# Key one-hots on two engines, a transposed pick buffer, one bias product and eleven gathered tiles in two chunks, in a graph network on one core

## The chip, the cores and the metric

The kernel runs on one core of one Trainium2 chip. The metric is the device time of one execution in microseconds (us), the median of several executions. Engines are named as in the profile: PE (matmuls), DVE (VectorE), ACT (ScalarE), POOL (GpSimd) and SP (SyncE, which here only starts DMAs).

## The reference, cut to what matters

A graph of 3125 nodes with 16 features, and 103125 edges sorted by their target node. Two graph convolutions come first; then an edge network with two rounds of a GRU, which is where the change lies:

```python
w = relu(edgefeats @ fnet_w1 + fnet_b1) @ fnet_w2 + fnet_b2      # one 16x16 matrix for each edge
W = w.reshape(-1, 16, 16)
for _ in range(2):
    xj = hx[edge_src]                                   # the source node's features
    m = einsum('ei,eio->eo', xj, W)                     # message of each edge
    agg = segment_sum(m, edge_dst, n_nodes) * inv_deg[:, None]
    hx = gru_cell(agg, hx, w_ih, w_hh, b_ih, b_hh)
```

Layer norms follow both halves.

## The kernel before, in words

Edges lie in tiles of 128 (one edge on each partition). The first stage (phase DEG) makes the edge network's hidden layer and the adjacency; two phases (GCN1, GCN2) are the convolutions. The two GRU rounds (phases GRU1 and GRU2, `g` = 0 and 1) each go through 58 chunks (`CHUNKS`) of 14 tiles (`CH`). Within a chunk:

- **The source features.** The first `POOL_T[s]` tiles of a chunk (`s` is the chunk's parity; 6 in both kinds) are gathered by POOL with an indirect DMA each (`gather`, L422 to L431), from indices that DVE copies (`take_idx`, L676). The other 8 are picked by PE: the keys of these 8 x 128 edges are loaded as a row broadcast to all partitions (`load_keys`, L353), DVE turns them into two one-hot matrices of 1024 columns (`make_key_hot`, L681: `key_hot[s][:, 0:1024]` for keys below 128 and `[:, 1024:2048]` for those from 128 on, one `is_equal` each), and PE multiplies each tile's one-hots by the node table, split into three bf16 parts (`pick`, L1009: six matmuls for a tile of at most 208 columns, 48 for a chunk). A pair of tiles fills one PSUM bank of the four in `pick_bank`, with 13 candidates (`LOWS`) of 16 features for each edge.
- **The choice among 13.** `pick_low` (L703) on DVE multiplies each pair by a mask (L715, 416 elements, from PSUM into `picked`) and then sums over the 13 candidates with one reduction (L720, 1664 elements into 128). `picked` is laid out `[tile, candidate, feature]`: the multiplication writes it in order, and the reduction reads it with a step of 16 elements (64 bytes).
- **The messages.** `widen` (L735, L741) multiplies the chunk's features by a window of 6 possible target nodes for each tile; ACT copies the window into SBUF and into PSUM bank 1 for it (`copy_window`, L463). On PE `window_sums` (L1023) multiplies them with the hidden layer (56 products, L1034) and sums the features themselves (14 products, L1039), into bank 0; ACT copies 360 columns of that bank out (`copy_sums`, L474). `slot_sums` (L1044) multiplies by the second weight matrix (4 products of 84 columns, L1049) and adds the bias (4 products of 24 or 18 columns, L1054: tile `j`'s sums lie in partition quarter `j % 4`, columns `TW + j // 4 * 6`, so each quarter has its own product). `turn_slots` (L1058) and `place_slots` (L1065) put the result in node order, and DVE adds it up (`add_placed`, L669).

The order is written out by hand. On PE a step for chunk `c` (L1114) is `place_slots(c - 3)`, `pick(c + 1)`, `turn_slots(c - 2)`, `window_sums(c)`, `slot_sums(c - 1)`. On DVE (L825) it is `make_key_hot(c + 2)`, `add_placed(c - 3)`, `take_idx(c + 3)`, `widen(c)`, `make_place(c - 1)`, in round 0 also `make_low(c + 1)` and `make_window(c + 1)` (L693, L699), then `pick_low(c + 1)`. On ACT (L508) it is `copy_slots(c - 2)`, `copy_sums(c)`, `copy_window(c + 1)`, `copy_msg(c - 1)`. SP starts the key row and the hidden rows of chunk `c + 2` (L391), each in one of four slots. POOL goes through the gathers with no other work. `pick(c + 1)` waits, pair by pair, until `pick_low(c)` has read the bank (L1013); `widen` waits for the gathers, the reduction and the window (L736 to L740).

Between the rounds the engines go through the GRU's gates one after another: PE's gate products (L1158), DVE, ACT's sigmoid (L530) and tanh (L532).

Of the kernel before, what the change touches and what calls it, by code (L numbers as in the profile page):

```python
# [6 lines left out]
P = 128  # L7
# [16 lines left out]

POOL_T = (6, 6)
PE_MAX = CH - min(POOL_T)
# [14 lines left out]
TW = CH * QW  # L41
XC = -(-CH // 4) * WIN
XW = CH * WIN * FEAT
# [6 lines left out]
def gnn_kernel(nc, x_in, xg_in, src_in, src_flat, dst_in, first_in, edge_t, w1_in, b1_in, gw1_in, gb1_in, gw2_in, gb2_in,  # L50
# [5 lines left out]
    with ctx:  # L56
# [20 lines left out]
        hidden_ring = [carve(CW) for s in range(4)]  # L77
        key_row = [carve(EC // 2).bitcast(f16) for s in range(4)]
        key_hot = [carve(KEYS * EC // 2).bitcast(bf16) for s in range(2)]
        picked = carve(PE_MAX * FEAT * LOWS).rearrange("p (j b f) -> p j b f", f=FEAT, b=LOWS)  # L80
        xsrc_rows = [carve((CH + 1) * FEAT) for s in range(4)]
# [3 lines left out]
        window = [carve(SLOTS) for s in range(2)]  # L85
        sums_sb = [carve(TW + XC) for s in range(2)]
        msg_sb = [carve(SLOTS) for s in range(2)]
# [60 lines left out]
        w2q = sb("w2q", [P, 4, HIDDEN])  # L148
        b2_rows = sb("b2_rows", [P, 4, HIDDEN])
        fold = sb("fold", [P, FEAT])  # L150
# [24 lines left out]
        mlp_bank, base_bank, xw_bank, count_bank = bank[4:6], bank[4:6], bank[6], bank[7]  # L175
        sum_bank, window_bank, slot_bank, place_bank, pick_bank = *bank[0:4], bank[4:8]

# [47 lines left out]
        gathered = [[sem(f"gathered{g}_{s}") for s in range(4)] for g in range(2)]  # L225
        key_row_in = [sem(f"key_row_in{s}") for s in range(4)]
        key_hot_ready = sem("key_hot_ready")
        hidden_in = [sem(f"hidden_in{s}") for s in range(4)]
        pick_done = sem("pick_done")
# [84 lines left out]
        def _(sp):  # L314
# [4 lines left out]
                     (slot_matrix, slot_in), (turned[:, :], xg_in), (gw1_blocks, gw1_in), (keys[:, :], keys_in),  # L319
                     (gw2_blocks[:, :], gw2_in), (b2_rows[:, :, :], b2_four), (w2q[:, :, :], w2_four), (fold[:, :], fold_in),  # L320
                     (wih[:, :], wih_t),
# [31 lines left out]
            def load_keys(g, c, r):  # L353
                if later(c, 4):
                    sp.wait_ge(key_hot_ready, c + (g * CHUNKS - 3))
                    sp.sem_inc(load_turn, 1)
                w = (CH - POOL_T[r % 2]) * P
                sp.dma_start(key_row[r][:, 0:w], keys_flat[:, ds(c * (CH * P) + POOL_T[r % 2] * P, w)].to_broadcast([P, w])
                             ).then_inc(key_row_in[r], 16)
# [7 lines left out]
            for k in range(GCN1, GRU2 + 1):  # L367
# [76 lines left out]
        def _(act):  # L444
# [18 lines left out]
            def copy_window(g, c, s):  # L463
                if later(c, 2):
                    act.wait_ge(summed, c + (g * CHUNKS - 1))
                if g == 0:
                    act.wait_ge(window_ready, c + 1)
                nc.scalar.activation(window[s], window_all[:, ds(c * SLOTS, SLOTS)], ACT.Copy).then_inc(window_copied, 1)
                if g > 0 or later(c, 1):
                    act.wait_ge(xwin_ready, c + g * CHUNKS)  # L470
                act.wait_ge(window_copied, c + (1 + g * CHUNKS))
                nc.scalar.activation(window_bank[:, 0:SLOTS], window[s], ACT.Copy).then_inc(window_shown, 1)

            def copy_sums(g, c, s):  # L474
                act.wait_ge(summed, c + (1 + g * CHUNKS))
                if later(c, 2):
                    act.wait_ge(slotted, c + (g * CHUNKS - 1))
                nc.scalar.activation(sums_sb[s], sum_bank[:, 0:TW + XC], ACT.Copy).then_inc(sums_copied, 1)  # L478

# [6 lines left out]
            def copy_slots(g, c, s):  # L486
                act.wait_ge(slot_turned, c + (1 + g * CHUNKS))
                if later(c, 2):
                    act.wait_ge(placed, c + (g * CHUNKS - 1))
                nc.scalar.activation(slots_sb[s], place_bank[0:SLOTS, 0:FEAT], ACT.Copy).then_inc(slots_copied, 1)  # L490

            for ph in range(DEG, GRU2 + 1):
# [9 lines left out]
                with act.If(general < 1):  # L502
                    if ph == DEG:
                        steps_of_two(act, keep_adjacency)
                    elif ph >= GRU1:
                        copy_window(g, 0, 0)

                        def step(c, s, r, n):  # L508
                            if later(c, 2):
                                copy_slots(g, c - 2, s)  # L510
                            copy_sums(g, c, s)
                            if within(c, 1):
                                copy_window(g, c + 1, 1 - s)
                            if later(c, 1):
                                copy_msg(g, c - 1, 1 - s)
                        steps(act, step)
                        copy_slots(g, CHUNKS - 2, 0)
                        copy_msg(g, CHUNKS - 1, 1)
                        copy_slots(g, CHUNKS - 1, 1)
                with act.Else():  # L520
                    if ph >= GRU1:
# [16 lines left out]
        def _(dve):  # L538
# [142 lines left out]
            def make_key_hot(g, c, s, r, n):  # L681
# [3 lines left out]
                w = (CH - POOL_T[s]) * P  # L685
                for a in range(KEYS):
                    last = nc.vector.tensor_scalar(key_hot[s][:, a * EC:a * EC + w], key_row[r][:, 0:w], keys[:, a:a + 1], None, ALU.is_equal)  # L687
                last.then_inc(key_hot_ready, 1)

# [13 lines left out]
            def pick_low(g, c, s, r):  # L703
# [7 lines left out]
                for j in range(0, mine, 2):  # L711
# [3 lines left out]
                    nc.vector.tensor_tensor(  # L715
                        picked[:, j:j + m, :, :], pick_bank[j // 2][:, 0:m * LOWS * FEAT].rearrange("p (j b f) -> p j b f", j=m, f=FEAT),
                        low.rearrange("p j (b o) -> p j b o", o=1).to_broadcast([P, m, LOWS, FEAT]), ALU.mult
                    ).then_inc(picked_low, pair_count(s, j))
                dve.wait_ge(picked_low, pairs_until(g, c) + PAIRS)
                nc.vector.tensor_reduce(xsrc[r][:, POOL_T[s]:CH, :], picked[:, 0:mine, :, :].rearrange("p j b f -> p j f b"), AX.X, ALU.add).then_inc(xsrc_ready, 1)  # L720

# [13 lines left out]
            def widen(g, c, s, r, n):  # L735
# [3 lines left out]
                if later(c, 2):  # L739
# [3 lines left out]
                    xsrc[r][:, 0:CH, :].rearrange("p j (o i) -> p j o i", o=1).to_broadcast([P, CH, WIN, FEAT]),  # L743
                    window_bank[:, 0:SLOTS].rearrange("p (j n o) -> p j n o", n=WIN, o=1).to_broadcast([P, CH, WIN, FEAT]),
                    ALU.mult).then_inc(xwin_ready, 1)
# [185 lines left out]
        def _(pe):  # L931
# [91 lines left out]
            def window_sums(g, c, s, r, n):  # L1023
# [13 lines left out]
                for j in range(CH):  # L1037
                    q, at = j % 4, TW + j // 4 * WIN
                    last = mm(sum_bank[q * 32:(q + 1) * 32, at:at + WIN], xsrc_rows[r][:, j * FEAT:(j + 2) * FEAT],  # L1039
# [3 lines left out]
            def slot_sums(g, c, s):  # L1043
# [187 lines left out]
```

## Time and profile before

| what | us |
|---|---|
| median of 3 runs (1314.72 to 1318.42) | 1316.35 |
| the profiled execution, its own time | 1314.73 |
| its span, first to last instruction | 1312.9 |
| DVE busy in the span | 1187.6 |
| PE busy in the span | 1066.6 |
| POOL busy in the span | 670.1 |
| ACT busy in the span | 302.4 |

The durations that are read below are those of the profiled execution, which took 1314.73 us, 1.8 us of them outside its span. A busy share over the whole span says little, since the stages differ: rows of one round, and of one chunk in it, are what counts. In a row of the timeline the first number is the start, the second the length from the first start to the last end of the instructions merged in it, `x` their count, and in brackets stands how long the engine had been idle before and what ended that. Neighbouring DVE instructions overlap by some 0.1 us, so the time that an instruction takes from the engine is the distance between its start and the next one's.

### The profile page before, as it was taken

To read this page: it belongs to the slowest core of one execution; us is meant where nothing else is said; L and a number is where in the kernel's file an instruction comes from. 1 tells how busy PE (TensorE), PEld (TensorE's weight loads), DVE (VectorE), ACT (ScalarE), POOL (GpSimd) and SP (SyncE) were. 2 spreads that over 40 slices of the span, in tenths; PEclk is the share of its full clock that TensorE was granted. 3 is DMA by queue.
4 is the path that set the end of the run, shared out by engine and by line. 5 is a ranking of instruction groups with operands and counts; after the bars stand their busy time and mean duration, and the time that the engine had idled before them with its cause. 6 is when DMAs were issued, how large, how long until landed. Compare 5 with 4: busy or idle time off the path is not lost.

```text
span 1312.9 us, 66741 instructions
## 1 busy us (share of the span) xinstructions
PE 1066.6 (81%) x26926; PEld 949.2 (72%) x26927; DVE 1187.6 (90%) x1958; ACT 302.4 (23%) x878; POOL 670.1 (51%) x700
## 2 busy tenths in 40 slices
PE   2888888675898888888888885798999989989974
PEld 1556655574787877777877775587888888888874
DVE  8899999635999999999999994899999999999993
ACT  0767767300111111111111111111111111111111
POOL 0000000001777777777777750677777777777740
PEclk9999999786899999999999995899999999999995
DMA  2222222202233222322233210232322332322310
GB/s 65 76 93 90 86 93 90 87 16 77 54 70 68 66 66 66 66 66 67 68 70 67 72 39 24 67 81 62 78 66 68 80 66 66 78 70 66 78 17 8
DMA packets 76077, 87.16 MB, mean 66 GB/s; under 512 B 18439, under 2 KB 60512, under 8 KB 76000
## 3 DMA queue, kind: packets, MB, share of 16 engines
q1 hardware_dynamic: 53728, 80.28, 20.3%
q0 software_dynamic: 22272, 5.75, 5.6%
q8 instruction: 61, 1.00, 0.3%
q14 instruction: 16, 0.13, 0.0%
HBM read 71.35 MB, written 14.60 MB: 65 GB/s over the span
## 4 chain that ended last, share of the span: by engine, by line
DVE 35%; PE 23%; issue 12%; DVEq 5%; ACT 0%
PE psum L1017 12%; DVE arena L720 11%; DVE arena L715 9%; DVE arena L741 8%; PE psum L1034 4%; PE psum L1039 2%; PE psum L1158 2%; DVE arena L687 2%; DVEq L667 1%; PE psum L1049 1%; DVE arena L679 1%; DVEq L715 1%; DVE arena L732 1%; DVE arena L674 1%; DVE arena L693 1%
## 5 line engine op out<-in xcount | busy, mean ns | idle before, releaser
L428 POOL DMA_INDIRECT arena<-table_dram,arena x696 | 669.9, 962 | 597.2 <-DVE arena L679 369.5
L1017 PE MATMUL psum<-rings,arena 128*128 128x208 bf16 (+1 forms) x5568 | 511.3, 253 | 7.4 <-DVE arena L687 5.8
L1017 PEld LDWEIGHTS psum<-rings,arena 128*128 128x128 bf16 x5568 | 482.9, 99 | 22.1 <-issue 10.0
L720 DVE TENSOR_REDUCE arena<-arena 128x128 f32<-128x1664 f32 x116 | 346.4, 2986 | 4.0
L715 DVE TENSOR_TENSOR arena<-psum,arena 128x416 f32<-128x416 f32 x464 | 242.0, 578 | 12.0 <-PE psum L1017 8.0
L1034 PE MATMUL psum<-arena 128*32 128x24 f32 x12992 | 172.4, 193 | 82.0 <-DVE arena L741 70.4
L1034 PEld LDWEIGHTS psum<-arena 128*32 128x32 f32 x12992 | 145.2, 110 | 107.3 <-issue 94.5
L741 DVE TENSOR_TENSOR arena<-arena,psum 128x1344 f32<-128x1344 f32 x116 | 178.2, 1536 | 0.1
L456 ACT ACTIVATE arena<-psum 128x416 f32 x272 | 146.9, 540 | 63.0 <-ACT arena L456 39.9
L478 ACT ACTIVATE arena<-psum 128x360 f32<-128x360 f32 x116 | 54.8, 472 | 354.0 <-PE psum L1039 354.0
L490 ACT ACTIVATE arena<-psum 84x16 f32<-84x16 f32 x116 | 21.1, 181 | 430.0 <-PE psum L1063 430.0
L993 PE MATMUL psum<-rings 128*128 128x156 bf16 x816 | 111.2, 245 | 4.9 <-DVE carry L653 4.9
L687 DVE TENSOR_SCALAR arena<-arena,keys 128x1024 bf16<-128x1024 f16 x232 | 102.2, 484 | 0.0
L1039 PE MATMUL psum<-arena 128*32 128x6 f32 x3248 | 78.0, 179 | 16.4 <-issue 3.6
L993 PEld LDWEIGHTS psum<-rings 128*128 128x128 bf16 x816 | 77.5, 99 | 17.0 <-DVE carry L653 5.0
L987 PE MATMUL psum<-carry,rings 128*128 128x26 bf16 x271 | 53.8, 198 | 37.8 <-ACT arena L456 27.8
L1039 PEld LDWEIGHTS psum<-arena 128*32 128x32 f32 x3248 | 58.2, 109 | 27.2 <-issue 27.2
L987 PEld LDWEIGHTS psum<-carry,rings 128*128 128x128 bf16 x271 | 26.7, 98 | 68.0 <-ACT arena L456 63.2
L646 DVE TENSOR_TENSOR rings<-iota_l,key_ln 128x1800 bf16<-128x1800 bf16 x68 | 74.1, 1090 | 0.0
L644 DVE TENSOR_TENSOR rings<-iota_h,src_h 128x1536 bf16<-128x1536 bf16 x68 | 65.1, 958 | 9.1 <-PE psum L987 7.6
L1049 PE MATMUL psum<-arena,w2q 128*32 128x84 f32 x928 | 62.2, 324 | 2.9 <-ACT arena L478 1.5
L964 PE MATMUL psum<-w_blocks,edges_sb 79*128 79x192 f32 x272 | 62.5, 353 | 0.1
(151 smaller groups left out, 782.0 us busy)
## 6 DMA issues: line engine op xcount, KB each, us to landing
arena<-keys_dram SPq DMA_DIRECT2D x116, 256.0 KB, 3.5
arena<-hidden_dram SPq DMA_DIRECT2D x116, 224.0 KB
hidden_dram<-fresh SPq DMA_DIRECT2D x68, 192.0 KB, 1.9
arena<-table_dram,arena POOLq DMA_INDIRECT x696
edges_sb<-in_edge_t SPq DMA_DIRECT2D x68, 78.0 KB
table_dram<-rings SPq DMA_DIRECT2D x4, 200.0 KB, 1.9
fresh<-in_dst SPq DMA_DIRECT2D x1, 408.0 KB
gidx<-in_src SPq DMA_DIRECT2D x1, 408.0 KB
```

The source lines that it names most:

```text
L428: pool.indirect_dma_start(out=xsrc[r][:, j, :], out_offset=None, in_=rows[ph], in_offset=bass.IndirectOffsetOnAxis(ap=idx[r][:, j:j + 1], ...
L456: nc.scalar.activation(adj[:, :, ds(first[u], W)], adj_sum[u], ACT.Copy).then_inc(adj_kept, 1)
L687: last = nc.vector.tensor_scalar(key_hot[s][:, a * EC:a * EC + w], key_row[r][:, 0:w], keys[:, a:a + 1], None, ALU.is_equal)
L715: nc.vector.tensor_tensor(picked[:, j:j + m, :, :], pick_bank[j // 2][:, 0:m * LOWS * FEAT].rearrange("p (j b f) -> p j b f", j=m, f=FEAT) ...
L720: nc.vector.tensor_reduce(xsrc[r][:, POOL_T[s]:CH, :], picked[:, 0:mine, :, :].rearrange("p j b f -> p j f b"), AX.X, ALU.add).then_inc(xs ...
L741: nc.vector.tensor_tensor(xwin[s].rearrange("p (j n i) -> p j n i", n=WIN, i=FEAT), xsrc[r][:, 0:CH, :].rearrange("p j (o i) -> p j o i", ...
L987: last = mm(adj_sum[u][:, :, 0:1], behind, carry[s][:, u, :], start=True, stop=False, skip_group_check=True)
L993: last = mm(to, hot_h[s][:, tile // 2, :, tile % 2], hot_l[s][:, tile // 2, :, tile % 2].rearrange("p (l n) -> p l n", n=WIN), start=(firs ...
L1017: last = mm(pick_bank[j // 2][:, at:at + (t1 - t0) * FEAT], key_hot[s][:, a * EC + j * P:a * EC + (j + 1) * P], parts[:, k, t0:t1, :], sta ...
L1034: mm(sum_bank[q * 32:(q + 1) * 32, j * QW:(j + 1) * QW], hidden_ring[r][:, j * HIDDEN:(j + 1) * HIDDEN], win[:, :, q * 4:(q + 1) * 4], sta ...
L1039: last = mm(sum_bank[q * 32:(q + 1) * 32, at:at + WIN], xsrc_rows[r][:, j * FEAT:(j + 2) * FEAT], window[s][:, j * WIN:(j + 1) * WIN], sta ...
L1049: mm(slot_bank[r * 32:(r + 1) * 32, 0:SLOTS], w2q[:, r, :], part[:, r, :], start=True, stop=False, tile_position=(0, 32 * r), skip_group_c ...
```

## The change

- `POOL_T` becomes `(6, 5)`: POOL gathers 5 tiles of an odd chunk, and PE picks 9. `PE_MAX` becomes 9, `PAIRS` 5, `EC` 1152; `pick_bank` gets bank 1 as its fifth. The window that ACT shows to DVE moves from bank 1 into spare columns of `slot_bank` (bank 2).
- The second half of the key one-hots goes to ACT (`make_high_hot`): `key_far = |keys[:, 1] - key|`, then `relu(1 - key_far)`. `load_keys` also waits until ACT has read the row, and `pick` until both halves are made. On ACT it is the first thing of a step, and `copy_msg` now goes ahead of `copy_window`.
- `picked` is laid out `[tile, feature, candidate]`: the masked multiplication writes with a step of 13 elements (52 bytes), and the reduction reads in order.
- The 14 feature sums get columns of their own, 6 for each tile; a memset at the start of each round zeroes them in all quarters, `copy_sums` copies 420 columns, and one bias product of 84 columns over all 128 partitions takes the place of the four.

```diff
-POOL_T = (6, 6)
+POOL_T = (6, 5)
...
+        key_far = [carve(EC // 2).bitcast(f16) for s in range(2)]
...
-        picked = carve(PE_MAX * FEAT * LOWS).rearrange("p (j b f) -> p j b f", f=FEAT, b=LOWS)
+        picked = carve(PE_MAX * FEAT * LOWS).rearrange("p (j f b) -> p j f b", f=FEAT, b=LOWS)
...
-        sums_sb = [carve(TW + XC) for s in range(2)]
+        sums_sb = [carve(TW + SLOTS) for s in range(2)]
...
-        sum_bank, window_bank, slot_bank, place_bank, pick_bank = *bank[0:4], bank[4:8]
+        sum_bank, slot_bank, place_bank, pick_bank = bank[0], bank[2], bank[3], bank[4:8] + bank[1:2]
+        window_shows = slot_bank[:, SPAN * 2:SPAN * 2 + SLOTS]
...
             def load_keys(g, c, r):
                 if later(c, 4):
                     sp.wait_ge(key_hot_ready, c + (g * CHUNKS - 3))
+                    sp.wait_ge(key_far_made, c + (g * CHUNKS - 3))
...
-                nc.scalar.activation(sums_sb[s], sum_bank[:, 0:TW + XC], ACT.Copy).then_inc(sums_copied, 1)
+                nc.scalar.activation(sums_sb[s], sum_bank[:, 0:TW + SLOTS], ACT.Copy).then_inc(sums_copied, 1)
...
+            def make_high_hot(g, c, s, r, n):
+
+                w = (CH - POOL_T[s]) * P
+                act.wait_ge(key_row_in[r], (n + g * SLOT_USES[r]) * 16)
+                if later(c, 2):
+                    act.wait_ge(high_hot_ready, c + (g * CHUNKS - 1))
+                nc.scalar.activation(key_far[s][:, 0:w], key_row[r][:, 0:w], ACT.Abs, bias=keys[:, 1:2], scale=-1.0).then_inc(key_far_made, 1)
+                act.wait_ge(key_far_made, c + (1 + g * CHUNKS))
+                if later(c, 2):
+                    act.wait_ge(pick_done, pairs_until(g, c) - PAIRS)
+                nc.scalar.activation(key_hot[s][:, EC:EC + w], key_far[s][:, 0:w], ACT.Relu,
+                                     bias=ones[:, 0:1], scale=-1.0).then_inc(high_hot_ready, 1)
...
+                        if g == 0:
+                            make_high_hot(0, 0, 0, 0, 1)
+                            make_high_hot(0, 1, 1, 1, 1)
                         copy_window(g, 0, 0)
 
                         def step(c, s, r, n):
+                            if within(c, 2):
+                                make_high_hot(g, c + 2, s, (r + 2) % 4, n + (r + 2) // 4)
                             if later(c, 2):
                                 copy_slots(g, c - 2, s)
                             copy_sums(g, c, s)
+                            if later(c, 1):
+                                copy_msg(g, c - 1, 1 - s)
                             if within(c, 1):
                                 copy_window(g, c + 1, 1 - s)
-                            if later(c, 1):
-                                copy_msg(g, c - 1, 1 - s)
...
+                        if g == 0:
+                            make_high_hot(1, 0, 0, 0, 1)
+                            make_high_hot(1, 1, 1, 1, 1)
...
-                for a in range(KEYS):
-                    last = nc.vector.tensor_scalar(key_hot[s][:, a * EC:a * EC + w], key_row[r][:, 0:w], keys[:, a:a + 1], None, ALU.is_equal)
-                last.then_inc(key_hot_ready, 1)
+                nc.vector.tensor_scalar(key_hot[s][:, 0:w], key_row[r][:, 0:w], keys[:, 0:1], None, ALU.is_equal).then_inc(key_hot_ready, 1)
...
-                        picked[:, j:j + m, :, :], pick_bank[j // 2][:, 0:m * LOWS * FEAT].rearrange("p (j b f) -> p j b f", j=m, f=FEAT),
+                        picked[:, j:j + m, :, :].rearrange("p j f b -> p j b f"), pick_bank[j // 2][:, 0:m * LOWS * FEAT].rearrange("p (j b f) -> p j b f", j=m, f=FEAT),
...
-                nc.vector.tensor_reduce(xsrc[r][:, POOL_T[s]:CH, :], picked[:, 0:mine, :, :].rearrange("p j b f -> p j f b"), AX.X, ALU.add).then_inc(xsrc_ready, 1)
+                nc.vector.tensor_reduce(xsrc[r][:, POOL_T[s]:CH, :], picked[:, 0:mine, :, :], AX.X, ALU.add).then_inc(xsrc_ready, 1)
...
+                    nc.vector.memset(sum_bank[:, TW:TW + SLOTS], 0.0)
...
             def pick(g, c, s):
                 pe.wait_ge(key_hot_ready, c + (1 + g * CHUNKS))
+                pe.wait_ge(high_hot_ready, c + (1 + g * CHUNKS))
...
-                    q, at = j % 4, TW + j // 4 * WIN
+                    q, at = j % 4, TW + j * WIN
...
-                    mm(slot_bank[r * 32:(r + 1) * 32, 0:SLOTS], w2q[:, r, :], part[:, r, :], start=True, stop=False,
+                    mm(slot_bank[r * 32:(r + 1) * 32, 0:SLOTS], w2q[:, r, :], part[:, r, :], start=True, stop=(r > 0),
                        tile_position=(0, 32 * r), skip_group_check=True)
-                for q in range(4):
-                    mine = len(range(q, CH, 4))
-                    to = slot_bank[q * 32:(q + 1) * 32, 0:SLOTS].rearrange("p (j n) -> p j n", n=WIN)[:, q:CH:4, :]
-                    last = mm(to, b2_rows[:, q, :], sums_sb[s][:, TW:TW + mine * WIN].rearrange("p (j n) -> p j n", n=WIN),
-                              start=False, stop=True, tile_position=(0, 32 * q), skip_group_check=True)
-                last.then_inc(slotted, 1)
+                mm(slot_bank[0:32, 0:SLOTS], b2_rows[:, :], sums_sb[s][:, TW:TW + SLOTS], start=False, stop=True,
+                   tile_position=(0, 0), skip_group_check=True).then_inc(slotted, 1)
```

## Rows read from the trace of the kernel before

**Rows 1.** The page's first part: busy us, share of the span, instructions
```profile
PE 1066.6 (81%) x26926; PEld 949.2 (72%) x26927; DVE 1187.6 (90%) x1958; ACT 302.4 (23%) x878; POOL 670.1 (51%) x700
```

**Rows 2.** Windows: rounds 0 and 1; us, busy (count) per engine, PEclk, DMA, GB/s
```profile
328.20:791.40 463.20, 396.52 (x11777) 367.11 (x11774) 456.45 (x733) 68.19 (x278) 327.69 (x342) 0.98 0.28 64
836.00:1274.00 438.00, 391.69 (x11819) 364.18 (x11820) 433.24 (x621) 67.94 (x278) 328.14 (x340) 0.99 0.29 67
```

**Rows 3.** The reduction's line, rounds 0 and 1: min/median/max ns, first to last start
```profile
L720 DVE TENSOR_REDUCE arena<-arena x58: 2946/2978/3039, 328.2 to 791.4; 128x128 f32<-128x1664 f32 x58
...
L720 DVE TENSOR_REDUCE arena<-arena x58: 2946/2993/3043, 836.9 to 1274.0; 128x128 f32<-128x1664 f32 x58
```

**Rows 4.** Timeline of DVE, one chunk of round 0
```profile
439.23 1.53 DVE L741 TENSOR_TENSOR arena<-arena,psum 128x1344 f32<-128x1344 f32 x1
440.69 0.24 DVE L732 TENSOR_SCALAR arena<-iota,slot_node 84x64 f32<-84x64 f32 x1
440.86 0.25 DVE L693 TENSOR_TENSOR arena<-rings,iota 128x104 f32 x1
...
441.33 2.08 DVE L715 TENSOR_TENSOR arena<-psum,arena 128x416 f32<-128x416 f32 x4
443.45 2.97 DVE L720 TENSOR_REDUCE arena<-arena 128x128 f32<-128x1664 f32 x1
446.34 0.99 DVE L687 TENSOR_SCALAR arena<-arena,keys 128x1024 bf16<-128x1024 f16 x2
447.25 0.20 DVE L674 TENSOR_TENSOR arena<-arena,psum 16x64 f32 x1
```

**Rows 5.** Groups by shape: DVE reductions that read in order (busy us, mean ns)
```profile
L755 DVE TENSOR_REDUCE var<-rings 128x25 f32<-128x400 f32 x2 | 1.1, 572 | 0.1
...
L592 DVE TENSOR_REDUCE worst<-rings 128x1 f32<-128x816 f32 x1 | 1.0, 996 | 0.0
```

**Rows 6.** Timeline of PE, one chunk of round 1
```profile
1059.38 1.36 PE L1034 MATMUL psum<-arena 128*32 128x24 f32 x110 [0.58 <-DVE arena L741]
...
1061.48 0.49 PE L1049 MATMUL psum<-arena,w2q 128*32 128x84 f32 x8
1061.76 0.26 PE L1054 MATMUL psum<-arena,b_rows 128*32 128x24 f32 x8
...
1062.04 4.29 PE L1017 MATMUL psum<-rings,arena 128*128 128x208 bf16 x48
1066.17 0.25 PE L1063 MATMUL psum<-fold,arena 128*84 128x16 f32 x2
1067.02 0.26 PE L1034 MATMUL psum<-arena 128*32 128x24 f32 x9 [0.60 <-DVE arena L741]
```

**Rows 7.** Timeline of PE, the end of round 0, after the last gathers
```profile
782.26 1.12 PE L1034 MATMUL psum<-arena 128*32 128x24 f32 x110
...
788.20 0.26 PE L1063 MATMUL psum<-fold,arena 128*84 128x16 f32 x2
```

**Rows 8.** Timeline of POOL, round 1
```profile
1063.20 0.94 POOL L428 DMA_INDIRECT arena<-table_dram,arena  x1 [0.31 <-issue]
1064.45 1.08 POOL L428 DMA_INDIRECT arena<-table_dram,arena  x1 [0.30 <-issue]
1065.84 0.94 POOL L428 DMA_INDIRECT arena<-table_dram,arena  x1 [0.30 <-DVE arena L679]
```

**Rows 9.** Groups by shape: ACT from SBUF into SBUF (busy us, mean ns)
```profile
L530 ACT ACTIVATE arena<-arena 128x800 f32<-128x800 f32 x2 | 1.8, 899 | 27.7 <-DVE arena L912 27.7
...
L532 ACT ACTIVATE arena<-arena 128x400 f32<-128x400 f32 x2 | 1.1, 558 | 2.6 <-DVE arena L916 2.6
```

**Rows 10.** Timeline: the start of round 0, and ACT between the rounds
```profile
314.99 1.36 ACT L499 ACTIVATE arena<-psum 128x384 f32<-128x384 f32 x4 [4.88 <-PE psum L944]
...
319.69 1.67 DVE L687 TENSOR_SCALAR arena<-arena,keys 128x1024 bf16<-128x1024 f16 x4
...
818.26 0.90 ACT L530 ACTIVATE arena<-arena 128x800 f32<-128x800 f32 x1 [13.22 <-DVE arena L912]
```

More of the change, by code:

```diff
@@ L41 @@
 TW = CH * QW
-XC = -(-CH // 4) * WIN
 XW = CH * WIN * FEAT
@@ L148, in gnn_kernel @@
         w2q = sb("w2q", [P, 4, HIDDEN])
-        b2_rows = sb("b2_rows", [P, 4, HIDDEN])
+        b2_rows = sb("b2_rows", [P, HIDDEN])
         fold = sb("fold", [P, FEAT])
@@ L226, in gnn_kernel @@
         key_row_in = [sem(f"key_row_in{s}") for s in range(4)]
+        key_far_made = sem("key_far_made")
         key_hot_ready = sem("key_hot_ready")
+        high_hot_ready = sem("high_hot_ready")
         hidden_in = [sem(f"hidden_in{s}") for s in range(4)]
@@ L319, in _ @@
                      (slot_matrix, slot_in), (turned[:, :], xg_in), (gw1_blocks, gw1_in), (keys[:, :], keys_in),
-                     (gw2_blocks[:, :], gw2_in), (b2_rows[:, :, :], b2_four), (w2q[:, :, :], w2_four), (fold[:, :], fold_in),
+                     (gw2_blocks[:, :], gw2_in), (b2_rows[:, :], b2_four), (w2q[:, :, :], w2_four), (fold[:, :], fold_in),
                      (wih[:, :], wih_t),
@@ L398, in _ @@
                                 sp.wait_ge(key_hot_ready, CHUNKS - 2 + c + 1)
+                                sp.wait_ge(key_far_made, CHUNKS - 2 + c + 1)
                                 load_keys(1, c, c)
@@ L471, in copy_window @@
                 act.wait_ge(window_copied, c + (1 + g * CHUNKS))
-                nc.scalar.activation(window_bank[:, 0:SLOTS], window[s], ACT.Copy).then_inc(window_shown, 1)
+                nc.scalar.activation(window_shows, window[s], ACT.Copy).then_inc(window_shown, 1)
             def copy_sums(g, c, s):
@@ L743, in widen @@
                     xsrc[r][:, 0:CH, :].rearrange("p j (o i) -> p j o i", o=1).to_broadcast([P, CH, WIN, FEAT]),
-                    window_bank[:, 0:SLOTS].rearrange("p (j n o) -> p j n o", n=WIN, o=1).to_broadcast([P, CH, WIN, FEAT]),
+                    window_shows.rearrange("p (j n o) -> p j n o", n=WIN, o=1).to_broadcast([P, CH, WIN, FEAT]),
                     ALU.mult).then_inc(xwin_ready, 1)
@@ L1190 @@
     w2_four[:, :, :, 0:FEAT] = flat("L1_gnn_fnet_w2", (HIDDEN, 4, 4, FEAT)).transpose(1, 0, 2, 3)
-    b2_four = np.zeros((4, 32, 4, 32), np.float32)
+    b2_four = np.zeros((4, 32, 32), np.float32)
     fold = np.zeros((4, 32, FEAT), np.float32)
     for q in range(4):
-        b2_four[q, 0:FEAT, q, 0:FEAT] = flat("L1_gnn_fnet_b2", (FEAT, FEAT))
+        b2_four[q, 0:FEAT, 0:FEAT] = flat("L1_gnn_fnet_b2", (FEAT, FEAT))
         fold[q, 0:FEAT, :] = np.eye(FEAT)
@@ L1211 @@
         "w2": flat("L1_gnn_fnet_w2", (HIDDEN, FEAT * FEAT)), "b2": flat("L1_gnn_fnet_b2", (1, FEAT * FEAT)),
-        "w2_four": w2_four.reshape(P, 4, HIDDEN), "b2_four": b2_four.reshape(P, 4, 32), "fold": fold.reshape(P, FEAT),
+        "w2_four": w2_four.reshape(P, 4, HIDDEN), "b2_four": b2_four.reshape(P, 32), "fold": fold.reshape(P, FEAT),
         "wih_t": turned("L1_gnn_gru_w_ih", (GATES, FEAT)), "whh": diagonal(turned("L1_gnn_gru_w_hh", (GATES, FEAT)), GROUP),
```

## The prediction, made before the changed kernel was run

> **What bounds the kernel now.** I read four views. The page's first part: DVE is busy for 90% of the span, PE for 81% [rows 1]. The windows then say where: in round 0 DVE is busy 456.45 of 463.20 us, in round 1 433.24 of 438.00, so nearly 99% in both, with PE at 86 and 89% [rows 2]. The line of the reduction gives the beat: its 58 starts of round 0 lie between 328.2 and 791.4, those of round 1 between 836.9 and 1274.0, so 57 steps of 8.13 and 57 of 7.67 us [rows 3]. The timeline of DVE shows a chunk without gaps [rows 4]. So DVE sets the end in 901 us of the 1312.9; a microsecond less on it in each chunk is worth 114 us, until another engine takes over. The question is which, and at what.
>
> Two engines are close. **PE** waits 0.58 and 0.60 us in a chunk for L741; from the start of the window products at 1059.38 to the end of the turn at 1066.42 it is at work for 7.04 us [rows 6]. **POOL**: gathers start 1.25 us apart, 1.39 where one takes 1.08, so six cost 7.5 to 7.64 us [rows 8]. In round 1 that is the beat itself, and POOL has nothing to spare.
>
> **The change on DVE, for each chunk.** *Reduction.* It takes 2.89 us, 443.45 to 446.34 [rows 4]. Reductions that read in order take 572 ns for 400 elements and 996 for 816, so 1.02 ns for one more [rows 5]; 1664 come to 1.86 us, less the 0.08 by which neighbours overlap 1.78, and 1872 (nine tiles) to 1.99. Gain: 1.11 in an even chunk, 0.90 in an odd one. *One-hots.* The two take 0.91 us together [rows 4]; one of 1024 columns costs half, 0.455, one of 1152 0.51. Gain: 0.455 and 0.40. *The ninth tile.* A fifth multiplication of 208 elements: four of 416 take 2.12 us, 0.53 each [rows 4], less 208 x 1.02 ns makes 0.32 more. Together: 1.56 less in an even chunk, 0.98 in an odd one, on average 1.27: DVE 6.86 us in round 0 and 6.40 in round 1. The memset of 84 columns comes twice in all; the nearest row, 104 elements, takes 0.25 us [rows 4]: nothing.
>
> *The stepped write* is the unknown. L715 will write each element 52 bytes behind the last. No row shows DVE writing so. The ends: nothing, since the multiplications that write in order already take 0.53 us for 416 elements, some 0.1 over their elements' time, and a late write holds up nobody until the reduction; or what the stepped read costs, (2978 - 1860) ns / 1664 = 0.67 ns for an element [rows 3, 5]; or worse, an element's time once more. A gain below nothing is excluded, since elements and count stay. I take nothing: the row with the penalty is a read, for whose data the engine has to wait; a write's result it needn't wait for. Both ends stay in the rivals.
>
> Here a page speaks against the change. The reduction that reads 64 bytes apart takes 1.6 times its in-order time [rows 3, 5]. The Trainium skill, SBUF — State Buffer (section "Door 1: The DMA port swizzle"), says that accesses which go to another 16-byte line each time pay a penalty, and doesn't exempt writes; the read agrees. By it the multiplications would pay what the reduction saves, which is the second rival.
>
> **On PE.** Four bias products end 0.26 us after they start; one of 84 columns, by the four of L1049 in 0.49, costs 0.12 [rows 6]: 0.14 less. Nine tiles in an odd chunk are six matmuls more, 4.29 / 48 each [rows 6]: 0.54, on average 0.27. So 7.04 becomes 7.17. At the end of round 0, after the last gathers, the same stretch took 6.20 us, 782.26 to 788.46, with shorter window products [rows 7]; by that it would be 6.33. I take 7.2, the row of the steady state, since gathers go on. The added wait on the ACT half holds up `pick`, and with it all of PE's queue; it is covered below. PE's wait for L741 goes; what is late next is PE itself.
>
> **On POOL.** Eleven gathers in two chunks, 11 x 1.25 plus 0.14 or 0.28, are 13.9 to 14.0 us [rows 8], so 7.0 a chunk: just under PE. DVE's index copies run three chunks ahead, so POOL isn't held.
>
> **On ACT.** From SBUF 800 elements take 899 ns and 400 take 558 [rows 9], 0.85 ns for one more; 1024 come to 1.09 us and 1152 to 1.20. Nothing shows these functions with a per-partition bias or on f16; bounds are that and twice that. Two a chunk: 2.3 us, at most 4.6; with the old work of 68.19 / 57 = 1.2 us [rows 2] ACT is busy 3.5 to 5.8 of 7.2. They come first in a step, while PE goes through the 4.29 us of `pick`; behind them `copy_slots`, `copy_sums`, `copy_msg` and `copy_window` are queued, and the first of these waits for the turn after `pick` anyway. The half that is made serves `pick` of the next step. I cost it at nothing; without that cover it would be 2.3 us on PE's path. Sixty more columns in `copy_sums`, 0.05, and `copy_window` behind `copy_msg`, are hidden by the 4 us until `widen`. The key row's second reader holds up SP's queue (hidden rows behind it) only if ACT were two chunks late.
>
> **The ends of the rounds.** At the start ACT is through with the gates at 316.35, DVE with its one-hots at 321.36 [rows 10]: ACT's first half is there at 318.8, in time. Between the rounds ACT idles 13.22 us ahead of the sigmoid [rows 10], which hides four more of its instructions, 4.8 us. Nothing.
>
> **Sum.** Largest of DVE 6.86 and 6.40, PE 7.2, POOL 7.0: 7.2 us in both rounds, PE's. 57 x (8.13 - 7.2) = 53.0 and 57 x (7.67 - 7.2) = 26.8; 1314.73 - 79.8 = **1235**. The profiled execution is 1.6 us under the median of the three runs shown; I leave that inside the range. With 7.0 for all, 1212; with 7.3 in both, 1246.
>
> **Rivals.** *First, the stepped write costs a part*, 0.2 to 0.5 ns an element over a mean of 1768: 0.35 to 0.9 us a chunk. Round 0 is then DVE's at 7.2 to 7.75, round 1 PE's at 7.2 or DVE's at up to 7.3: 1235 to 1270. For: the step of 52 bytes is nearly as long as the read's 64. Against: what is said above. Chance 0.10.
>
> *Second, it costs as much as the stepped read*, 0.67 x 1768 = 1.19 us: DVE 8.05 and 7.59, and the change on DVE is given back; 57 x 0.08 x 2 = 9 us are left: **1306**. For: the same lines, the same steps [rows 3, 5]. By the rule of SBUF — State Buffer in the Trainium skill it comes out here; for reads the trace agrees. Chance 0.12.
>
> *Third, slower:* L715 pays an element's time once more, 1.02 ns [rows 5]. It decides from 1.27 us / 1768 = 0.72 ns on, only a little above the price of the read. At 1.02 DVE is at 8.66 and 8.20: 57 x 0.53 x 2 = 60 us more, **1375**. For: such an operation also reads PSUM and a mask. Against: no row pays so much. Chance 0.12.
>
> *Fourth, the change does what it says but POOL and PE keep a part of their old beat* (window products at their longest, gathers at 1.39): that is 7.3 to 7.5 and 1246 to 1269, inside the forecast's range.
>
> **How the numbers follow.** The forecast, 7.0 to 7.5 us a chunk, has 0.66; the rivals 0.10, 0.12 and 0.12. The time is the likeliest case's, 1235; its own range is 1212 to 1269. The range that holds 8 in 10 takes in the first rival and the lower half of the second: 1210 to 1310; the third stays outside. The measurement tells 0.3%, some 4 us, from no change. Faster: 0.66 + 0.10 + half of the second, 0.82; the same 0.06 (the rest of the second); slower 0.12.
>
> **What would show it.** Right: the reduction at 1.8 to 2.1 us; L715 still 0.5 to 0.6 us for 416; DVE with gaps in both rounds, ended by PE at L715; PE without its wait for L741, at work over 95%; a beat of 7.0 to 7.3 equal in both rounds; ACT's two at 1.1 to 1.2 us, and no wait for them at `pick`. Wrong: L715 at 0.8 us or more with DVE still gapless (second or third rival); PE waiting at L1017 for ACT; POOL waiting for nothing and `widen` for its gathers.

## The result, and the profile after

The changed kernel takes 1305.74 us (median of 4 runs, 1304.75 to 1306.20), the kernel before, run beside it, 1317.38: a ratio of 0.9909, 95% interval 0.9883 to 0.9935. It is faster by 0.9%. The forecast was 1235; the range, 1210 to 1310, holds the time, but where the second rival stood (1306), not where the forecast did. The profiled execution took 1306.16 us, its span is 1304.3.

The windows of the two rounds, after (us, then busy us and count of PE, PEld, DVE, ACT and POOL, granted clock, DMA share, GB/s):

```profile
330.00:780.00 450.00, 408.93 (x11464) 374.84 (x11463) 439.69 (x695) 199.84 (x387) 299.15 (x311) 0.98 0.28 67
830.00:1260.00 430.00, 402.75 (x11488) 374.89 (x11486) 425.35 (x591) 200.32 (x388) 294.87 (x312) 0.99 0.28 70
```

DVE is busy for 98 and 99%, as in [rows 2]; ACT has gone from 15% to 45, POOL down, PE up from 86 to 91% in round 0. The bound has not moved. The line of the reduction, after (min/median/max ns, first to last start):

```profile
L744 DVE TENSOR_REDUCE arena<-arena x58: 1885/1996/2104, 327.2 to 785.1; 128x128 f32<-128x1664 f32 x29, 128x144 f32<-128x1872 f32 x29
...
L744 DVE TENSOR_REDUCE arena<-arena x58: 1885/1994/2104, 833.3 to 1264.5; 128x128 f32<-128x1664 f32 x29, 128x144 f32<-128x1872 f32 x29
```

57 steps make the beat: 8.03 us in round 0 (8.13 before) and 7.56 in round 1 (7.67), answering to [rows 3]. From first to last reduction the rounds are 5.3 and 5.9 us shorter, 11.2 together, close to the 11.6 between the medians. The two profiled executions lie only 8.6 apart (1314.73 and 1306.16), since the stretch between the rounds' reductions (791.4 to 836.9 before, 785.1 to 833.3 after) has become 2.7 us longer. Where the microseconds of a chunk go shows in the timeline of DVE, an even and an odd chunk of round 0:

```profile
500.02 1.53 DVE L765 TENSOR_TENSOR arena<-arena,psum 128x1344 f32<-128x1344 f32 x1
...
502.17 3.09 DVE L739 TENSOR_TENSOR arena<-psum,arena 128x416 f32<-128x416 f32 x4
505.29 1.89 DVE L744 TENSOR_REDUCE arena<-arena 128x128 f32<-128x1664 f32 x1
507.09 0.48 DVE L712 TENSOR_SCALAR arena<-arena,keys 128x1024 bf16<-128x1024 f16 x1
507.48 0.20 DVE L700 TENSOR_TENSOR arena<-arena,psum 16x64 f32 x1
...
507.70 1.56 DVE L765 TENSOR_TENSOR arena<-arena,psum 128x1344 f32<-128x1344 f32 x1
...
509.91 3.48 DVE L739 TENSOR_TENSOR arena<-psum,arena 128x416 f32<-128x416 f32 x5 [0.15 <-issue]
513.42 2.10 DVE L744 TENSOR_REDUCE arena<-arena 128x144 f32<-128x1872 f32 x1
515.44 0.51 DVE L712 TENSOR_SCALAR arena<-arena,keys 128x1152 bf16<-128x1152 f16 x1
515.87 0.20 DVE L700 TENSOR_TENSOR arena<-arena,psum 16x64 f32 x1
...
516.07 1.54 DVE L765 TENSOR_TENSOR arena<-arena,psum 128x1344 f32<-128x1344 f32 x1
```

Read from start to start: the reduction takes 1.80 us (505.29 to 507.09) and 2.02 where it took 2.89 [rows 4]; the multiplications take 3.12 and 3.51 where they took 2.12; the one-hots take 0.39 and 0.43. The chunk of [rows 4] is one of the longer ones of before, with 0.91 us for its two one-hots and 8.27 from one L741 to the next; the chunk after it took 0.79 and 8.12:

```profile
447.50 1.53 DVE L741 TENSOR_TENSOR arena<-arena,psum 128x1344 f32<-128x1344 f32 x1
...
454.63 0.87 DVE L687 TENSOR_SCALAR arena<-arena,keys 128x1024 bf16<-128x1024 f16 x2
455.42 0.20 DVE L674 TENSOR_TENSOR arena<-arena,psum 16x64 f32 x1
...
455.62 1.54 DVE L741 TENSOR_TENSOR arena<-arena,psum 128x1344 f32<-128x1344 f32 x1
```

So against the beat of 8.13 the even chunk is 0.45 us shorter (7.68) and the odd one with its ninth tile 0.24 longer (8.37): 0.10 on average, which is what the beat shows. Groups by shape of the kernel before (busy us, mean ns, then idle before and its releaser):

```profile
L720 DVE TENSOR_REDUCE arena<-arena 128x128 f32<-128x1664 f32 x116 | 346.4, 2986 | 4.0
L715 DVE TENSOR_TENSOR arena<-psum,arena 128x416 f32<-128x416 f32 x464 | 242.0, 578 | 12.0 <-PE psum L1017 8.0 <-DVE arena L795 0.2 <-DVE arena L693 0.2
...
L1034 PE MATMUL psum<-arena 128*32 128x24 f32 x12992 | 172.4, 193 | 82.0 <-DVE arena L741 70.4 <-issue 4.7
```

and of the changed kernel:

```profile
L739 DVE TENSOR_TENSOR arena<-psum,arena 128x416 f32<-128x416 f32 x464 | 360.2, 889 | 14.2 <-PE psum L1043 7.3 <-DVE arena L717 2.0 <-issue 0.6
...
L1060 PE MATMUL psum<-arena 128*32 128x24 f32 x12992 | 175.5, 193 | 44.4 <-DVE arena L765 33.4 <-issue 1.9
...
L507 ACT ACTIVATE arena<-arena,ones 128x1024 bf16<-128x1024 f16 x58 | 66.6, 1149 | 12.9 <-PE psum L1043 6.6
L503 ACT ACTIVATE arena<-arena,keys 128x1024 f16<-128x1024 f16 x58 | 66.2, 1141 | 8.5 <-issue 8.5
```

A multiplication of 416 elements has gone from 578 to 889 ns. PE still waits for `widen`, now L765 (33.4 us in all, 70.4 before), and `pick` (L1043) appears nowhere with a wait for ACT's half.

### The profile page after: what moved, and what is told of

It reads as the page before. It is cut to its first block, busy times and chain, and to the rows that moved or that the text cites. A ratio compares the mean times of both kernels' runs of the same rounds, so it can differ in the third digit from the quotient of the medians.

```text
span 1304.3 us, 66869 instructions
## 1 busy us (share of the span) xinstructions
PE 1100.0 (84%) x26578; PEld 979.1 (75%) x26579; DVE 1170.8 (90%) x1902; ACT 579.2 (44%) x1110; POOL 609.6 (47%) x642
## 4 chain that ended last, share of the span: by engine, by line
PE 38%; DVE 23%; issue 10%; DVEq 3%; ACT 0%; ACTq 0%
PE psum L1043 23%; DVE arena L739 9%; PE psum L1060 7%; DVE arena L744 6%; DVE arena L765 4%; PE psum L1065 2%; PE psum L1075 2%; PE psum L1180 2%; DVE arena L756 1%; PE psum L1092 1%; DVEq L739 1%; DVEq L693 1%; PE psum L1077 1%; DVE arena L712 1%; PE psum L1085 0%
## 5 line engine op out<-in xcount | busy, mean ns | idle before, releaser
L433 POOL DMA_INDIRECT arena<-table_dram,arena x638 | 609.4, 955 | 639.5 <-DVE arena L705 410.0
L1043 PE MATMUL psum<-rings,arena 128*128 128x208 bf16 (+1 forms) x5916 | 539.7, 252 | 11.0 <-DVE arena L712 5.4
L1043 PEld LDWEIGHTS psum<-rings,arena 128*128 128x128 bf16 x5916 | 510.6, 99 | 29.6 <-issue 13.8
L739 DVE TENSOR_TENSOR arena<-psum,arena 128x416 f32<-128x416 f32 x522 | 381.5, 848 | 14.2 <-PE psum L1043 7.3
L744 DVE TENSOR_REDUCE arena<-arena 128x128 f32<-128x1664 f32 x116 | 231.4, 1994 | 4.0
L1060 PE MATMUL psum<-arena 128*32 128x24 f32 x12992 | 175.5, 193 | 44.4 <-DVE arena L765 33.4
L483 ACT ACTIVATE arena<-psum 128x420 f32<-128x420 f32 x116 | 60.4, 520 | 295.5 <-PE psum L1065 295.5
L765 DVE TENSOR_TENSOR arena<-arena,psum 128x1344 f32<-128x1344 f32 x116 | 178.5, 1539 | 1.0 <-ACT psum L477 0.9
L507 ACT ACTIVATE arena<-arena,ones 128x1024 bf16<-128x1024 f16 x116 | 139.4, 1202 | 19.3 <-PE psum L1043 6.6
L503 ACT ACTIVATE arena<-arena,keys 128x1024 f16<-128x1024 f16 x116 | 138.1, 1190 | 8.5 <-issue 8.5
L1065 PE MATMUL psum<-arena 128*32 128x6 f32 x3248 | 73.1, 179 | 17.6 <-issue 7.8
L1075 PE MATMUL psum<-arena,w2q 128*32 128x84 f32 x928 | 67.2, 323 | 2.1 <-issue 2.0
```

The source lines that it names most:

```text
L433: pool.indirect_dma_start(out=xsrc[r][:, j, :], out_offset=None, in_=rows[ph], in_offset=bass.IndirectOffsetOnAxis(ap=idx[r][:, j:j + 1], ...
L503: nc.scalar.activation(key_far[s][:, 0:w], key_row[r][:, 0:w], ACT.Abs, bias=keys[:, 1:2], scale=-1.0).then_inc(key_far_made, 1)
L507: nc.scalar.activation(key_hot[s][:, EC:EC + w], key_far[s][:, 0:w], ACT.Relu, bias=ones[:, 0:1], scale=-1.0).then_inc(high_hot_ready, 1)
L739: nc.vector.tensor_tensor(picked[:, j:j + m, :, :].rearrange("p j f b -> p j b f"), pick_bank[j // 2][:, 0:m * LOWS * FEAT].rearrange("p ( ...
L765: nc.vector.tensor_tensor(xwin[s].rearrange("p (j n i) -> p j n i", n=WIN, i=FEAT), xsrc[r][:, 0:CH, :].rearrange("p j (o i) -> p j o i", ...
L1043: last = mm(pick_bank[j // 2][:, at:at + (t1 - t0) * FEAT], key_hot[s][:, a * EC + j * P:a * EC + (j + 1) * P], parts[:, k, t0:t1, :], sta ...
```

## The experiments

The theory after the result: a write to SBUF with a step of 52 bytes costs 0.6 ns an element ((3.12 - 2.12) us / 1664), and gives back what the reduction gains. Two other explanations of the longer multiplication were open: ACT's new work beside it, and something in its source, the PSUM bank.

**1. The same layout, written in order.** The buffer and the reduction stay as changed; only the order in which the multiplication goes through its elements is turned, so that the step is in the read of PSUM.

```diff
-                        picked[:, j:j + m, :, :].rearrange("p j f b -> p j b f"), pick_bank[j // 2][:, 0:m * LOWS * FEAT].rearrange("p (j b f) -> p j b f", j=m, f=FEAT),
-                        low.rearrange("p j (b o) -> p j b o", o=1).to_broadcast([P, m, LOWS, FEAT]), ALU.mult
+                        picked[:, j:j + m, :, :], pick_bank[j // 2][:, 0:m * LOWS * FEAT].rearrange("p (j b f) -> p j f b", j=m, f=FEAT),
+                        low.rearrange("p j (o b) -> p j o b", o=1).to_broadcast([P, m, FEAT, LOWS]), ALU.mult
```

> The changed kernel, but the masked multiplication goes through its elements in the order of its output: the write and the reduction's read are in order, and the step (16 elements) is in the read of PSUM. Theory, the stepped write to SBUF costs 0.6 ns an element: L739 falls from 0.89 us to 0.58 for 416 elements, the reduction stays at 1.89 and 2.10, DVE gets gaps, and PE or POOL sets a beat of 7.0 to 7.4 us in both rounds: 1212 to 1260 us. Rival, the multiplication is slowed by something else of the change (ACT's new work beside it, the fifth bank): L739 stays at 0.85 to 0.9 us and the time at 1306. Second rival, a step in the PSUM read costs what the one in the write did: L739 at 0.8 to 0.9, 1306 too, but then L715 of the next-but-one run tells it from the first rival.

Measured: 1256.63 us, ratio to before 0.9559 (0.9536 to 0.9582). The groups of this kernel:

```profile
L739 DVE TENSOR_TENSOR arena<-psum,arena 128x416 f32<-128x416 f32 x464 | 247.5, 583 | 29.5 <-PE psum L1043 23.4 <-DVE arena L820 0.2
...
L1060 PE MATMUL psum<-arena 128*32 128x24 f32 x12992 | 173.4, 193 | 15.6 <-DVE arena L765 5.2 <-issue 1.7
```

With ACT's work and the fifth bank still there, the multiplication is back at 583 ns: neither slows it, nor does a step of 64 bytes in PSUM. DVE now waits for PE's picks (23.4 us), and PE's wait for `widen` has gone from 33.4 to 5.2 us. One wait has grown: that of `widen` for ACT's copy of the window, 0.9 us in all in the changed kernel, is now (us in total, times, longest)

```profile
DVE arena L765 <- ACT psum L477: 18.4, 39, 1.0
```

The bound has moved to PE, as its windows show (a stretch of round 0, then one of round 1):

```profile
400.00:560.00 160.00, 153.69 (x4480) 142.94 (x4478) 150.01 (x269) 76.81 (x151) 117.95 (x124) 1.00 0.29 73
...
1000.00:1200.00 200.00, 190.39 (x5416) 178.57 (x5417) 179.75 (x284) 96.79 (x189) 141.52 (x150) 0.99 0.29 74
```

PE is busy 96 and 95%, DVE 94 and 90. The reduction's starts give the beat:

```profile
L744 DVE TENSOR_REDUCE arena<-arena x58: 1885/1996/2105, 327.3 to 747.2; 128x128 f32<-128x1664 f32 x29, 128x144 f32<-128x1872 f32 x29
...
L744 DVE TENSOR_REDUCE arena<-arena x58: 1885/1996/2106, 795.1 to 1214.3; 128x128 f32<-128x1664 f32 x29, 128x144 f32<-128x1872 f32 x29
```

That is 7.37 and 7.35 us, equal in both rounds: the case that was forecast, 0.16 above the forecast's 7.2.

**2. Eight picked tiles in every chunk.** `POOL_T = (6, 6)` in the changed kernel.

> The changed kernel with six gathered tiles in every chunk (eight picked), the rest as changed. Theory, DVE still sets the beat and the ninth picked tile is a cost: without it DVE comes to 7.6 us in round 0 and 7.1 in round 1, POOL to 7.5 to 7.64 in both, so about 7.65 and 7.6: 57 x 0.48 + 57 x 0.05 = 30 us under before, 1284 us, so faster than the changed kernel by some 20. Rival, the ninth tile costs nothing since something else sets the beat: 1306 or more, as POOL goes back to six gathers a chunk.

Measured: 1280.16 us, ratio 0.9745 (0.9722 to 0.9768), which lies clear of the changed kernel's 0.9883 to 0.9935. The reduction's line:

```profile
L744 DVE TENSOR_REDUCE arena<-arena x58: 1885/1886/1889, 327.1 to 765.4; 128x128 f32<-128x1664 f32 x58
...
L744 DVE TENSOR_REDUCE arena<-arena x58: 1885/1886/1889, 812.5 to 1236.4; 128x128 f32<-128x1664 f32 x58
```

The beats are 7.69 and 7.44 us. So the ninth picked tile, put in to relieve POOL, costs the changed kernel 0.34 and 0.13 us a chunk, 26 us in all, since DVE carries it and is the bound. In round 1 of this run `widen` waits for gathers too, 6.7 us in all: the six gathers begin to count there.

**3. The stepped write alone**, on the kernel before.

```diff
-        picked = carve(PE_MAX * FEAT * LOWS).rearrange("p (j b f) -> p j b f", f=FEAT, b=LOWS)
+        picked = carve(PE_MAX * FEAT * LOWS).rearrange("p (j f b) -> p j f b", f=FEAT, b=LOWS)
...
-                        picked[:, j:j + m, :, :], pick_bank[j // 2][:, 0:m * LOWS * FEAT].rearrange("p (j b f) -> p j b f", j=m, f=FEAT),
+                        picked[:, j:j + m, :, :].rearrange("p j f b -> p j b f"), pick_bank[j // 2][:, 0:m * LOWS * FEAT].rearrange("p (j b f) -> p j b f", j=m, f=FEAT),
...
-                nc.vector.tensor_reduce(xsrc[r][:, POOL_T[s]:CH, :], picked[:, 0:mine, :, :].rearrange("p j b f -> p j f b"), AX.X, ALU.add).then_inc(xsrc_ready, 1)
+                nc.vector.tensor_reduce(xsrc[r][:, POOL_T[s]:CH, :], picked[:, 0:mine, :, :], AX.X, ALU.add).then_inc(xsrc_ready, 1)
```

> The kernel before with the transposed pick buffer alone (stepped write, reduction in order). Theory, the stepped write costs 0.6 ns an element by itself: L715 at 0.85 to 0.9 us for 416 elements, the reduction at 1.88, DVE's chunk 0.1 us shorter, 1300 to 1312 us. Rival, it is ACT's new work that slows the multiplication: L715 stays at 0.58, DVE's chunk is 1.1 us shorter, the gathers set 7.6 us in both rounds, 1280 us.

Measured: 1303.89 us, ratio 0.9918 (0.9890 to 0.9946). Its groups:

```profile
L715 DVE TENSOR_TENSOR arena<-psum,arena 128x416 f32<-128x416 f32 x464 | 360.1, 885 | 7.4 <-PE psum L1017 2.5 <-DVE arena L693 0.2 <-DVE arena L795 0.2
L720 DVE TENSOR_REDUCE arena<-arena 128x128 f32<-128x1664 f32 x116 | 218.8, 1886 | 4.0
```

885 ns with no work of ACT's beside it: the write's step by itself. Taken alone the new layout is worth 0.8%, as much as the whole change.

**4. ACT's half of the one-hots alone**, on the kernel before: `make_high_hot` with its calls, semaphores and waits as in the diff above, and one `is_equal` on DVE; order, layout, banks and bias as before.

> The kernel before with the second half of the key one-hots on ACT alone. Theory, ACT hides it and DVE gains 0.45 us a chunk: 7.68 us in round 0; in round 1 DVE would come to 7.2, but POOL holds the beat at 7.6: 57 x 0.45 + 57 x 0.05, some 28 us, 1287 us; L715 stays at 0.58 us. Rival, ACT's 2.3 us in front of its copies delay PE or DVE: 1300 to 1320 us with waits for ACT at the pick or the window; or L715 gets longer beside ACT's work.

Measured: 1281.54 us (1277.07 to 1286.24), ratio 0.9761 (0.9721 to 0.9802). The reduction starts from 326.9 to 767.8 and from 812.6 to 1237.2:

```profile
L744 DVE TENSOR_REDUCE arena<-arena x58: 2959/2996/3019, 326.9 to 767.8; 128x128 f32<-128x1664 f32 x58
...
L744 DVE TENSOR_REDUCE arena<-arena x58: 2962/3007/3037, 812.6 to 1237.2; 128x128 f32<-128x1664 f32 x58
```

The beats are 7.74 and 7.45 us. ACT hides its 2.3 us (neither `pick` nor `widen` has a wait for it), and the multiplication beside it stays at 578 ns:

```profile
L739 DVE TENSOR_TENSOR arena<-psum,arena 128x416 f32<-128x416 f32 x464 | 241.8, 578 | 10.4 <-PE psum L1042 6.4
```

This one part is worth more than the whole change.

**5. and 6. The size of the step.** The kernel before, its buffer spread out, so that neighbouring elements lie 2 or 4 apart (the diff with 4 has 4 in place of 2); the reduction then reads with steps of 128 or 256 bytes.

```diff
-        picked = carve(PE_MAX * FEAT * LOWS).rearrange("p (j b f) -> p j b f", f=FEAT, b=LOWS)
+        picked = carve(PE_MAX * FEAT * LOWS * 2).rearrange("p (j b f e) -> p j b f e", f=FEAT, b=LOWS, e=2)[:, :, :, :, 0:1].rearrange("p j b f e -> p j b (f e)")
```

> The kernel before with its pick buffer spread out: the multiplication writes with a step of 2 elements (8 bytes), the reduction reads with a step of 32 (128 bytes). Theory A, what costs is to go to another 16-byte line with each element: two writes lie in a line, L715 stays near 0.58 us for 416 elements. Theory B, any step in the write costs: L715 at 0.8 to 0.9 us, and a chunk 1 us longer. The reduction: 2.98 us as before if the distance doesn't matter, more if it does.

Measured: 1321.96 us, one run. Groups with the write's step at 8 bytes:

```profile
L720 DVE TENSOR_REDUCE arena<-arena 128x128 f32<-128x1664 f32 x116 | 352.8, 3041 | 4.0
L715 DVE TENSOR_TENSOR arena<-psum,arena 128x416 f32<-128x416 f32 x464 | 242.2, 579 | 12.6 <-PE psum L1017 8.5 <-DVE arena L795 0.2 <-DVE arena L693 0.2
```

> The same with a step of 4 elements (16 bytes) in the write and of 64 (256 bytes) in the read. Theory A and B: L715 at 0.89 us, as with the step of 13, and a chunk longer by 1.0 to 1.2 us, some 1430 us. If only the longer step of 52 bytes costs: 0.58.

Measured: 1450.27 us, one run. Groups with the step at 16 bytes:

```profile
L715 DVE TENSOR_TENSOR arena<-psum,arena 128x416 f32<-128x416 f32 x464 | 370.0, 915 | 8.8 <-PE psum L1017 3.1 <-DVE arena L795 0.2
L720 DVE TENSOR_REDUCE arena<-arena 128x128 f32<-128x1664 f32 x116 | 354.4, 3055 | 4.0
```

A step of 8 bytes is free (579 ns, against 578 in order), one of 16 costs all there is to pay (915). For the reduction it makes next to no difference whether its elements lie 64, 128 or 256 bytes apart (2986, 3041, 3055 ns). Theory B falls, and theory A fits: what counts is whether the next element still shares a short stretch with the last. No step between 8 and 16 bytes was run, so that it is the 16-byte line, and not merely a step above 8 bytes, is not shown.

**7. The four bias products of before**, in the in-order kernel of experiment 1: `slot_sums`, the columns of the 14 sums, `copy_sums` and the weights' layout are those of the kernel before, the memset goes.

> The changed kernel with the write in order, and the four bias products of before in place of the one. PE sets the beat here. The trace shows 0.66 us from the first second-weight product to the next pick with one bias product, 0.56 with four before. Theory, the one product is slower on PE by 0.1 us a chunk, as it goes through 84 columns in one quarter where four went side by side: 1245 us. Rival, as forecast, it saves 0.14: 1272 us.

Measured: 1263.32 us, ratio 0.9590 (0.9561 to 0.9621), an interval that overlaps that of experiment 1. My theory here falls: the one product is not slower. Nor is the forecast's 0.14 us a chunk shown; 6.7 us between the medians would be 0.06. It isn't settled.

**8. Both halves on DVE**, in the in-order kernel: `make_high_hot` with its calls and waits goes, and the two `is_equal` of before are back.

> The changed kernel with the write in order, and both halves of the one-hots on DVE. DVE comes to 7.35 us in round 0 and 6.9 in round 1, PE to 7.3. Theory, PE and DVE then share the beat in round 0 and PE keeps it in round 1: 1254 to 1265 us, so ACT's half is worth little once the write is in order. Rival, it is needed: with DVE at PE's beat the two hold each other up, 1270 us or more. Where ACT's work in the step itself was what held PE's chain up, it gets faster: under 1252.

Measured: 1259.88 us, ratio 0.9571 (0.9530 to 0.9613); not to be told from experiment 1. In a stretch of round 0 both engines are nearly full, PE for 96% and DVE for 98% (the columns of the windows above):

```profile
400.00:720.00 320.00, 308.43 (x8991) 288.01 (x8989) 314.21 (x586) 57.15 (x219) 236.11 (x244) 1.00 0.33 75
```

With the write in order DVE has just room for both halves, and ACT's half, worth 2.4% in experiment 4, is worth nothing that these runs show.

**9. The in-order layout alone**, on the kernel before: the diffs of experiments 3 and 1 joined, so that both the write and the reduction's read are in order.

> The kernel before with the transposed pick buffer alone, filled in order (the step in the read of PSUM). DVE's chunk falls by 1.1 us, to 7.0 in round 0 and 6.55 in round 1. Theory, six gathers then set the beat at 7.5 to 7.64 us in both rounds: 1315 - 57 x 0.53 - 57 x 0.07, 1281 us, with POOL never idle but for its 0.3 us between gathers. Rival, POOL isn't a bound and PE's 7.04 is: 1247 us.

Measured: 1274.37 us, ratio 0.9696 (0.9668 to 0.9725). The waits of this kernel have a new row (us in total, times, longest):

```profile
DVE arena L741 <- DMA arena<-table_dram,arena: 56.4, 46, 2.7
```

`widen` waits for the gathers, which it never did before: six gathers are the bound. The reduction's line:

```profile
L720 DVE TENSOR_REDUCE arena<-arena x58: 1885/1886/1889, 325.7 to 762.3; 128x128 f32<-128x1664 f32 x58
...
L720 DVE TENSOR_REDUCE arena<-arena x58: 1885/1886/1891, 806.6 to 1236.6; 128x128 f32<-128x1664 f32 x58
```

The beats are 7.66 and 7.54 us, so the two rounds are 34 us shorter, as was worked out ahead. The time is 7 us better than expected all the same; what lies outside the beats gave that, and its cause isn't shown.

**10. In order, with six and six.** `POOL_T = (6, 6)` in the kernel of experiment 1.

> The changed kernel with the write in order and six gathered tiles in every chunk. DVE has 6.6 and 6.1 us, PE 6.9. Theory, the gathers set the beat at 7.5 to 7.64 us: 1276 to 1284 us, as with the in-order write alone, so the eleven gathers of the change are worth 20 us and more where DVE is out of the way, after they cost 20 where it isn't. Rival, PE's 6.9 sets it: 1235 us.

Measured: 1272.35 us, ratio 0.9689 (0.9659 to 0.9718). The waits of 300 us in round 0 show the same row, and POOL's timeline has gathers 1.25 us apart without a break:

```profile
DVE arena L765 <- DMA arena<-table_dram,arena: 24.2, 20, 2.2
```

```profile
505.53 0.94 POOL L433 DMA_INDIRECT arena<-table_dram,arena  x1 [0.30 <-issue]
506.78 0.94 POOL L433 DMA_INDIRECT arena<-table_dram,arena  x1 [0.30 <-issue]
508.03 0.94 POOL L433 DMA_INDIRECT arena<-table_dram,arena  x1 [0.31 <-issue]
```

So the same edit, a gather less in every second chunk, costs 26 us where DVE is the bound (experiment 2) and gains 16 where it isn't (1272.35 against 1256.63). Of all these kernels that of experiment 1 has the lowest ratio, 4.4% under before; those of 7 and 8 can't be told from it.

## Why the prediction was wrong

- **What bounds the kernel**: right. DVE set the beat before and still does; a microsecond on it was worth 114 us (experiment 6 made the chunks 1.16 and 1.18 us longer, by its reductions' starts, and the time 132, 1450.27 against 1318.30 beside it). POOL as the next bound at six gathers is shown by experiments 9 and 10.
- **The step that failed: "The stepped write is the unknown ... I take nothing: the row with the penalty is a read, for whose data the engine has to wait; a write's result it needn't wait for."** The write costs 0.60 ns an element, nine tenths of the read's 0.67. Over four multiplications that is 1.00 us, against 1.09 that the reduction saves. The reasoning that a write needn't be waited for was plausible and had no row behind it; the one row with a step at all ([rows 3] beside [rows 5]) said 0.67, and I set it aside as a different kind of access. The second rival had the mechanism, the place and nearly the size: 8.05 and 7.59 us on DVE, 1306 us; measured were 8.03, 7.56 and 1305.74. That it comes out to the microsecond is luck: its price of the write (0.67 for 0.60) and its gain on the one-hots were both somewhat too high. It should have had the larger chance.
- **The rule of the Trainium skill**, SBUF — State Buffer (section "Door 1: The DMA port swizzle"), that accesses to another 16-byte line each time are penalised: here it fits DVE's writes too. A step of 8 bytes, two elements in a line, is free (579 ns), as the passage's "need ≥2 hits per line" has it. A step of 16 bytes, the 4 fp32 elements that the same passage gives for how far one can stride for free, costs the whole price here (915 ns).
- **Reduction, one-hots, ninth tile**: 1.80 and 2.02 us where 1.78 and 1.99 were worked out, 0.39 and 0.43 for 0.455 and 0.51. The gain on the one-hots is smaller than forecast all the same, since the pair of [rows 4], 0.91 us, is one of the longer ones; the next pair took 0.79. The fifth multiplication cost 0.39, not 0.32; it has a stepped write of its own. Right, but for these two.
- **The ninth tile as a relief**: that it costs DVE was in the sum, but not what follows when DVE stays the bound: then it should not be made at all. It was 26 us of loss, which hid what ACT's half brought.
- **ACT**: right. 1.14 to 1.15 us each for 1024 elements (1.09 to 2.18 were the bounds), and no wait for it at `pick`. The window's copy behind ACT's other work, which was said to be hidden, is so in the changed kernel; in experiment 1 `widen` waits 18.4 us for it in all. Experiment 8, without that work, is no faster.
- **The case forecast** exists, as experiment 1: DVE with gaps, PE at 95 to 96%, the beat equal in both rounds. It came to 1256.63, inside that case's own 1212 to 1269; PE's 7.2 was 0.16 too low. The bias products' 0.14 isn't shown: the one product ends 0.33 us after its start (its trace, below) where the four took 0.26 [rows 6]. Without that gain the sum for PE is 7.31; the rest stays open.

```profile
1080.99 0.33 PE L1077 MATMUL psum<-arena,b_rows 128*32 128x84 f32 x2
```

## What to carry to other kernels

Turning a layout round so that the reader goes in order moves the step to the writer, and DVE pays it there too; look for a third place to put it, here the read of PSUM, which was free. When several edits are made together and the sum moves little, take them one at a time: here one was worth 2.4%, one 0.8%, and one, made for a bound that hadn't come yet, cost 2%. Relieving the second engine by loading the first pays only once the first is no longer the bound.

## What the runs showed of the hardware that was not expected

DVE reads PSUM with a step of 64 bytes as fast as in order (583 against 578 ns for 416 elements), while SBUF costs 0.60 ns an element when written 52 bytes apart (from start to start; the mean duration grows by 0.75) and 0.67 when read 64 apart. The cost of a write sets in between steps of 8 and 16 bytes (579 and 915 ns), and that of a read hardly grows with the distance: reductions that read 64, 128 and 256 bytes apart take 2986, 3041 and 3055 ns.
